# Gated cross-attention with a mixture of experts: another order for the last attention steps and the choice of experts

### What does this kernel compute?

```python
x = x + tanh(g_xattn) * attention(layernorm(x), ctx)      # 16 heads of 128, 8 key heads, 64 context tokens
x = x + tanh(g_ffn)  * ffn(layernorm(x))

def ffn(x):                                   # 4 experts of hidden width 512, a shared one of 256
    probs = softmax(x @ gate_w.T)             # per token, 4 values
    weight, idx = top_k(probs, 2)
    y = sum over e of combine[:, e] * (silu(x @ w1[e].T) * (x @ w3[e].T)) @ w2[e].T
    return y + (silu(x @ sw1.T) * (x @ sw3.T)) @ sw2.T
```

### Which lines change?

Only the order of steps on the engines changes; no step is added, removed or altered.

- PE: `turn_x2(4)` moves between the two halves of `attend(6)`; `places(0)` and `gate_logits(4)` go ahead of `attend(7, 1)`, `turn_x2(5)` behind it; both halves of `attend(7)` go before `shared_up(0)`; `gate_logits` 5 to 7 and `turn_x2` 6 and 7 move between shared steps; `places(1)` moves into block 0.
- ACT: the list in the last steps is shifted to match: `split_p(6, 0)` ahead of `normal_x2(4)`, the weight tiles from 12 on later.
- DVE: `choose(0)` goes ahead of `split_p(7, 0)`; `list_first` behind `read_logits(7)`; `choose(1)` behind `split_block(0)`, `settle(1)` and `spots(1, 4, 6)` into block 0.
- POOL: `split_w(2)` ahead of `normal_p(2)`, and from there each tile one place earlier; `scale_x2(6)` and `scale_x2(7)` with fewer tiles ahead of them.

```diff
 # tensor
             attend_and_turn(5)
+            attend(6, 0)
             turn_x2(4)
-            attend_and_turn(6)
+            turn_p(7, 0)
+            attend(6, 1)
+            turn_p(7, 1)
+            places(0)
+            attend(7, 0)
+            gate_logits(4)
+            attend(7, 1)
             turn_x2(5)
-            attend(7, 0)
-            gate_logits(5)
-            places(0)
+
             pe.wait_ge(wf_lo, JS)
             pe.wait_ge(x1_ok, NT - 2)
             shared_up(0)
-            attend(7, 1)
-            turn_x2(6)
+            gate_logits(5)
             pe.wait_ge(x1_ok, NT - 1)
             shared_up(1)
+            turn_x2(6)
             shared_turn(0)
+            shared_up(2)
             gate_logits(6)
-            shared_up(2)
             shared_turn(1)
-            turn_x2(7)
             pe.wait_ge(settled, 1)
             shared_down(0)
             shared_up(3)
-            gate_logits(7)
+            turn_x2(7)
             shared_turn(2)
             shared_down(1)
+            gate_logits(7)
             shared_up(4)
...
             shared_down(5)
-            places(1)
             e = [expert_of(0)]
+            turn_block(0)
             shared_turn(7)
-            turn_block(0)
             shared_down(6)
...
                 if i == 0:
                     shared_down(7)
+                    places(1)
                     pe.wait_ge(s_out, NT)
 # scalar
-            for n in range(2, 6):
+            for n in range(2, 5):
...
+            split_p(5, 1)
+            split_x2(3)
+            exponent(7)
+            split_p(6, 0)
+            normal_x2(4)
             split_p(6, 1)
+            split_w(12)
+
+            split_p(7, 0)
             split_x2(4)
-            split_w(14)
-            normal_x2(5)
-            split_p(7, 0)
-            split_w(15)
-
+            split_w(13)
             split_p(7, 1)
             act.wait_ge(lsub_ok, 1)
             t1 = GROUPS[0][1]
             act.activation(lexp[:, 0:t1, :], lsub[:, 0:t1, :], ACT.Exp).then_inc(lexp_ok, 1)
             act.activation(warm[:, :], mhalf[:, 0:1], ACT.Silu)
+            normal_x2(5)
             split_x2(5)
+            split_w(14)
+            shared_silu(0)
             normal_x2(6)
-            shared_silu(0)
+            split_w(15)
+
+            shared_silu(1)
+            split_x2(6)
+            shared_split(0)
+            normal_x2(7)
+            shared_silu(2)
+            shared_split(1)
             split_w(16)
...
             shared_out(NT - 3)
+            split_block(0)
             shared_split(NT - 1)
-            split_block(0)
 # vector
+            add_attention(5)
             split_p(6, 1)
+            choose(0)
+            split_p(7, 0)
             split_x2(4)
-            add_attention(5)
             statistics(5)
             aggregate(5)
-            split_p(7, 0)
-            choose(0)
-            read_logits(4)
-
             split_p(7, 1)
             add_attention(6)
             statistics(6)
             aggregate(6)
-            split_x2(5)
             settle(0)
-            shared_gate(0)
-            read_logits(5)
+            read_logits(4)
             add_attention(7)
             statistics(7)
             aggregate(7)
-            list_first()
-
+
+            split_x2(5)
+            shared_gate(0)
+            spots(0, 0, 2)
+            read_logits(5)
+            shared_gate(1)
             split_x2(6)
-            spots(0, 0, 2)
-            shared_gate(1)
             shared_split(0)
-            read_logits(6)
             spots(0, 2, 4)
             shared_gate(2)
+            read_logits(6)
             shared_split(1)
-            split_x2(7)
             select(0)
             shared_gate(3)
+            split_x2(7)
+            shared_split(2)
             read_logits(7)
-            shared_split(2)
+            list_first()
             shared_gate(4)
...
-            choose(1)
             shared_gate(7)
             shared_split(6)
-            settle(1)
+            split_block(0)
+            choose(1)
             shared_split(7)
-            split_block(0)
-            spots(1, 4, 6)
...
                     weigh(0)
+                    settle(1)
+                    spots(1, 4, 6)
                     spots(1, 6, 8)
 # gpsimd
+            split_w(2)
             normal_p(2)
-            split_w(2)
+            split_w(3)
             scale_x2(0)
             normal_p(3)
-            split_w(3)
-            for n in range(2, 6):
-                split_w(2 * n)
+            split_w(4)
+            for n in range(2, 5):
+                split_w(2 * n + 1)
                 scale_x2(n - 1)
-                split_w(2 * n + 1)
+                split_w(2 * n + 2)
                 normal_p(n + 2)
+            split_w(11)
+            scale_x2(4)
+            normal_p(7)
             split_w(12)
+            split_w(13)
             scale_x2(5)
-            split_w(13)
+            scale_x2(6)
             split_w(14)
-            scale_x2(6)
+            scale_x2(7)
             split_w(15)
-            scale_x2(7)
             split_w(16)
```

More of the change, by code:

```diff
@@ L877, in _ @@
             act.activation(warm[:, :], mhalf[:, 0:1], ACT.Silu)
+            normal_x2(5)
             split_x2(5)
+            split_w(14)
+            shared_silu(0)
             normal_x2(6)
-            shared_silu(0)
-            split_w(16)
[L883 to L887, removed]
+            split_w(15)
[5 more added lines that the diff above has]
+            shared_split(1)
+            split_w(16)
+            shared_out(0)
+            shared_silu(3)
             split_x2(7)
-            shared_split(1)
+            shared_split(2)
             split_w(17)
-            for n in range(3, NT):
+            for n in range(4, NT):
                 shared_out(n - 3)
```

### What did one profiled run look like?

How to read it: one execution, slowest core, us unless ns; L and a number is a source line. 1 busy time by engine, 2 the same in 40 slices (tenths; PEclk the granted TensorE clock), 3 DMA queues, 4 the chain that set the end, 5 groups by cost and what they waited for, 6 DMA issues and landing times.

```text
span 254.5 us, 4802 instructions
## 1 busy us (share of the span) xinstructions
PE 220.9 (87%) x1490; PEld 190.5 (75%) x1490; DVE 153.9 (60%) x352; ACT 119.7 (47%) x225; POOL 130.3 (51%) x121
## 2 busy tenths in 40 slices
PE   3999999989999997475998779899999999998720
PEld 1787677869999996474897668788988988987620
DVE  0499879998997887467947586633433533432300
ACT  3477787557646567344344333343444444442300
POOL 4134220563599998944248550646446546624322
PEclk9999999999999999979799999999999999999985
DMA  6745346120224444310012210323332432421231
GB/s 219 252 142 170 115 186 199 62 62 0 64 79 149 147 144 144 117 51 21 1 63 90 82 39 1 64 41 53 53 62 45 61 66 43 59 47 22 23 41 22
DMA packets 12775, 20.99 MB, mean 82 GB/s; under 512 B 2032, under 2 KB 7664, under 8 KB 12752
## 3 DMA queue, kind: packets, MB, share of 16 engines
q1 hardware_dynamic: 9104, 15.71, 19.1%
q0 software_dynamic: 3648, 4.98, 12.0%
HBM read 16.10 MB, written 4.59 MB: 81 GB/s over the span
## 4 chain that ended last, share of the span: by engine, by line
PE 51%; DMA 23%; DVE 8%; issue 7%; ACT 4%; POOL 3%; POOLq 1%; SPq 1%; DVEq 0%; ACTq 0%
DMA out_dram<-probs,tok 17%; DMA raw<-kvq_dram 5%; PE bankR L358 4%; PE bankP L242 4%; PE bankQ L242 4%; PE bankP L244 4%; PE bankP L243 4%; PE bankQ L244 4%; PE bankQ L243 4%; PE bankS L242 4%; PE bankS L244 4%; PE bankS L243 4%; ACT probs L808 3%; PE bankR L405 2%; PE bankP L335 2%
## 5 line engine op out<-in xcount | busy, mean ns | idle before, releaser
L1443 POOL DMA_INDIRECT out_dram<-probs,tok x19 | 30.1, 1586 | 50.4 <-ACT probs L808 36.4
L1415 POOL TENSOR_TENSOR reg<-raw,reg 128x768 fp32r<-128x768 f32 x16 | 29.3, 1840 | 5.0 <-ACT reg L765 5.0
L242 PE MATMUL bankS<-reg,hT 128*128 x76 | 22.9, 301 | 2.4 <-DVE hT L1204 1.5
L1434 POOL DMA_INDIRECT probs<-x2d,tok x19 | 20.3, 1067 | 6.5 <-issue 4.9
L1383 POOL TENSOR_TENSOR w_lo<-raw,w_hi 128x512 fp32r<-128x512 f32 x8 | 10.4, 1298 | 23.6 <-ACT w_hi L689 23.6
L244 PE MATMUL bankS<-reg,hT 128*128 x76 | 21.4, 281 | 0.0
L243 PE MATMUL bankS<-reg,hT 128*128 x76 | 21.4, 281 | 0.0
L795 ACT CAST hT<-bankR 128x512 fp32r<-128x512 f32 x19 | 11.1, 586 | 20.5 <-PE bankR L552 20.5
L1396 POOL TENSOR_TENSOR probs<-probs,rcp 128x1024 f32<-128x1024 f32 x8 | 15.3, 1908 | 9.6 <-DVE rcp L993 9.6
L1204 DVE TENSOR_TENSOR hT<-bankR,hT 128x512 fp32r<-128x512 f32 x19 | 13.1, 692 | 10.3 <-ACT hT L795 10.2
L242 PEld LDWEIGHTS bankS<-reg,hT 128*128 128x128 f32 x76 | 14.4, 189 | 2.8 <-issue 2.8
(11 more groups left out here) (232 smaller groups left out, 711.0 us busy)
## 6 DMA issues: line engine op xcount, KB each, us to landing
raw<-ffn_dram SPq DMA_DIRECT2D x18, 384.0 KB, 3.2
raw<-kvq_dram SPq DMA_DIRECT2D x7, 384.0 KB, 3.3
probs<-wo_dram SPq DMA_DIRECT2D x8, 256.0 KB, 2.7
x_sb<-x_dram SPq DMA_DIRECT2D x1, 1024.0 KB, 6.2
x2d<-xn SPq DMA_DIRECT2D x8, 128.0 KB, 1.7
out_dram<-x_sb SPq DMA_DIRECT2D x8, 128.0 KB
probs<-x2d,tok POOLq DMA_INDIRECT x19, 2.8
out_dram<-probs,tok POOLq DMA_INDIRECT x19, 3.8
```

Of the source, the lines that this page charges most:

```text
L242: eng.matmul(acc, l_hi, r_hi, start=start, stop=False, **kw)
L1415: pool.tensor_tensor(lo, raw[:, (m + 2) % RS, :], hi.bitcast(F32), ALU.subtract).then_inc(wf_lo, 1)
L1434: pool.indirect_dma_start(out=x_blk[:, i % 4, :], out_offset=None, in_=x2d[:, :], in_offset=bass.IndirectOffsetOnAxis(ap=tok[:, i:i + 1], ...
L1443: pool.indirect_dma_start(out=out[:, :], out_offset=bass.IndirectOffsetOnAxis(ap=tok[:, i:i + 1], axis=0), in_=y_blk[:, i % 4, :], in_offs ...
```

### How long did it take before?

| | |
|---|---|
| median of three runs | 257.95 us (255.85 to 260.48) |
| profiled execution | 256.24 us, span 254.5 us |
| mean granted clock of TensorE | 0.970 |
| PE busy | 220.9 us (87% of the span) |
| DVE busy | 153.9 us (60%) |
| POOL busy | 130.3 us (51%) |
| ACT busy | 119.7 us (47%) |
| mean DMA rate | 82 GB/s over the span |

### What did the forecast say?

TensorE bounds the expert blocks; the stretch before loses 17.4 us, mostly idle behind VectorE. Losses after of 9.7 give a gain of 7.7: span 246.8, 248.5 for the profiled execution, forecast 249 us, range 244.5 to 254.5.

### What happened to the run time?

Faster: a run takes 3.0% less time than it did.

The changed kernel takes **249.13 us** (median of 10 runs, 248.2 to 250.83) where the kernel before, on the same chip, takes 257.38 (255.45 to 260.48): a ratio of 0.970, 95% interval 0.966 to 0.974. The forecast was 249. Some executions are over 1.5% longer than the fastest of their kernel; the medians here count them, the ratios leave them out. The profiled execution of the changed kernel took 249.0 us, its span is 247.3.

What follows compares the result with a forecast made beforehand.

Steps and rivals of the forecast that it cites:

- `shared_down(7)`: PE beside block 0: waits for the second choice, now behind `split_block(0)`; loses 0.8 us (0 to 1.5).
- Rival E: Stretch before the expert blocks: order does not matter, VectorE's sum of work paces it; 256 us, chance 0.03.
- Rival C: GpSimd against VectorE: every POOL operation holds, so `raise_e` adds its 2.94 us to the `spots`; 251.4 us, chance 0.05.
- Rival A: Weight tiles miss the choices on VectorE: 6.0 us lost, gain 11.4, 244.8 us; sign a short `gt`; chance 0.18.
- Rival B: First blocks: gain given back as VectorE becomes the bound, four more waits, 3.2 us; 251.7 us, chance 0.17.
- Rival D: After the new wait at `attend(7, 0)`: clock falls and stays down through the shared steps; 263.5 us, chance 0.05.
- `places(0)`, `attend(7, 0)`: PE behind the first choice, which meets POOL's tiles 12 and 13: waits 2.4 us, other end 1.0.
- gather of `turn_block(5)`: Block 5 waits 0.9 us for its gather, as now, with the same scatter and gather ahead on GpSimd.
- fall of the clock: After the new wait at `attend(7, 0)`: not in the sum; a short fall costs 1.5 us, left to the range.
- granted clock 1.00 in all windows: Sign for the forecast: PE at full clock, with no wait over 2.5 us between 98 and 150.
- The loss before, 17.4 us: PE from 98.5 to 164.0 in the kernel before: 14.2 us idle plus 3.2 us of low clock.
- From then on each POOL slot holds the next tile: GpSimd after `split_w(2)` moves ahead of `normal_p(2)`: tiles one further ahead, taken as 0 us, at most 1.8 if late.

Runs made afterwards that it cites:

- y_warm: Changed kernel plus 16 transposes of the identity on PE, result unread, in the wait ahead of `places(0)`: 248.32 us, ratio 0.962 to the kernel before.
- u_pool: Changed kernel with GpSimd's weight tiles back in the order of before: 253.35 us, ratio 0.972 to the kernel before (259.75 us in that session).
- u_second: Changed kernel with the second choice (`choose(1)`, `settle(1)`, `places(1)`) back at its old places: 251.33 us, ratio 0.968 to the kernel before.
- z_again: Changed kernel with weight tiles 12, 13 behind `scale_x2(5)`, `scale_x2(6)`, first gather ahead of first scatter, `gate_logits(7)` behind `shared_up(4)`: 245.61 us, ratio 0.961.

### Why the prediction came out

**The mechanism.** The blocks start earlier by what the stretch loses, and VectorE's order set most of that loss, as forecast: of the 8.1 us of waits after the change VectorE ends 5.4, the gather 1.76 and ScalarE 0.92. Both long waits and the low clock behind them went, and the waits that came instead stand where the sum put them, but for `shared_down(7)`. **Rival E** falls with that. **Rival C** falls with the `spot` inside `raise_e`. **Rival A** falls too, though its sign was read off the wrong instruction: `gt` is short, 0.21 us, and yet both tiles hold the choice, in `eq` and `keep`. **Rival B**: DVE is busy 9.05 of 9.50 us in 138.6 to 148.1, but PE waits only 0.92 + 0.57 us there; POOL's additions stretch single instructions of `choose(1)` to at most 0.80 us. **Rival D**, the clock staying low, fell as a long fall; the short one, which the text named at 1.5 us and left to the range, came.

**The sizes.** The terms of the sum, and what the rows of after show:

| term | predicted | measured |
|---|---|---|
| `places(0)`, `attend(7, 0)` | 2.4 | 1.73 + 0.63 = 2.36 |
| `turn_x2(6)` | 1.3 | 0.90 |
| `gate_logits(7)` | 1.4 | 1.14 |
| shared turns | 0.7 | 0.20 |
| `shared_down(7)` | 0.8 | under 0.2 |
| `turn_block(2)`, `turn_block(3)` | 1.0, 0.8 | 0.92, 0.57 |
| second token table | 0.4 | 0.23 |
| gather of `turn_block(5)` | 0.9 | 1.76 |
| fall of the clock | 0 | 0.33 x 5.1 = 1.7 |

The sum is 9.7 predicted and 9.8 measured, but not by the same terms, so that the two agree, and with them the 249, is luck. The waits ahead of the gather's were 8.8 predicted and 6.3 measured: the small ones were taken one by one as if each reached PE. `shared_down(7)` shows why: from `gt` at 134.13 to the split at 137.02 `choose(1)` takes 2.9 us (3.3 predicted), and `up_block(0)` on PE lasts until 137.4, which is when the split's operand is there. Against these 2.5 us stand 0.9 of the gather and 1.7 of the clock. The statement "granted clock 1.00 in all windows" was **wrong**: the text saw a new wait of 1.9 us, between the 1.3 us that the kernel before passes without a fall and the 2.87 us that it does not, and left a short fall to the range instead of putting it into the sum. The runs show a fall behind 1.73 and 0.63 us, behind 1.44, even behind 0.80 and 1.19, and not every time. The first token table, at 125.0 (near 124), has the fall ahead of it, and `turn_block(5)`, at 157.3 (near 156), the fall and the gather.

The loss before, 17.4 us, is somewhat too high in its clock term. At the lower level a stretch of work does not take twice as long: in the kernel before `attend(7, 0)` takes 2.70 us at 0.50 (110.08 to 112.78), `attend(6, 1)` 1.52 us at 1.00 (102.73 to 104.25). So 1.18 of 2.70 us are lost and not 1.35, which makes an estimate of 2.8 us out of the 3.2, and of 1.5 out of the 1.7 after (y_warm: 1.55). The stretch became 6.7 us shorter, not 7.7. With the clock so priced, waits and clock give 17.0 - 9.6 = 7.4; the other 0.7 stand in PE's busy time, which the prediction took as unchanged (without the clock's part about 51.0 us before and 51.7 after in this stretch). What they are is open. The end gained back 0.5: from 226.1 to the end of the span it takes 21.2 us, before, from 232.8 to 254.5, 21.7. So the span fell by 7.2.

"From then on each POOL slot holds the next tile", priced at 0, was right in its cost (`normal_p(2)` starts at 62.38, before at 62.31) and said too little: the one trace of u_pool shows 4.2 us of waits that this order keeps away, by bringing the last normalizations and the scales of the last norms ahead of weight tiles.

### What carries over to other kernels?

Price a wait only after asking how long the engine that would wait is still busy; small waits added up one by one overstate the loss, and here they hid a fall of the clock put at 0 and a gather's wait taken at half its length. When a change shortens waits, look also at the clock behind the waits that stay: work whose result nobody needs, put into one wait of 1.73 us, took away a fall that cost about 1.6 in the trace beside it. And place GpSimd's large tiles beside VectorE work that nothing waits for: two tiles moved by one place each took 2.4 us of waits off the first choice.

### What was not expected of the hardware?

The clock dropped to the lower level (0.50, 1.2 GHz, in parts of these windows) behind idle times of 0.8 to 1.7 us, in another place from kernel to kernel, and cost 1.6 to 3.4 us each time by the granted clock. Waits of 1.73 us (u_second) and 1.25 us (z_again) passed at 1.00.

A VectorE instruction with one SBUF input waits for a GpSimd tile too: `keep` takes 1.70 us and 0.17 undisturbed. The Trainium skill (page "SBUF — State Buffer", section "Who interferes with whom") lets a `tensor_scalar` contend in VectorE's 2-port modes, and says that whoever issues first holds the other. The trace agrees on both: GpSimd waits for VectorE as well, as its `vare` row shows, 1.07 us beside a `spot` that ends at 114.87, where the same instruction takes 0.22 at 106.25 (timeline of POOL, changed kernel):

```profile
106.25 0.22 POOL L1416 TENSOR_SCALAR vare<-mv 128x1 f32<-128x1 f32 x1 [1.90 <-DVE mv L1040]
...
113.87 1.07 POOL L1416 TENSOR_SCALAR vare<-mv 128x1 f32<-128x1 f32 x1
```

The same gather needed 2.92 and 4.24 us from its start to the work that waits for it in two executions of the changed kernel.
